# The last expert's two down products, placed and split differently

### What is the reference?

```python
topk_weight, topk_idx = jax.lax.top_k(scores, C)
xg = flat_x[topk_idx]
g = jnp.einsum('ecd,eid->eci', xg, Wg)
u = jnp.einsum('ecd,eid->eci', xg, Wu)
h = jax.nn.gelu(g, approximate=False) * u
eo = jnp.einsum('eci,edi->ecd', h, Wd)
eo = eo * topk_weight[..., None]
flat_out = jnp.zeros_like(flat_x).at[topk_idx.reshape(-1)].add(eo.reshape(-1, d))
```

### What was edited?

In the last expert's body, the down product of the expert before is done two eighths at a time in steps 0 to 3 and not at all in steps 4 to 7. `expert_out` of that expert moves from after the last body to step 4 of it. The last expert's own down product is done for the first half of the tokens over all 8 eighths, then for the second half, each half in a bank of its own (`ps_c` and `ps_t[0]`) and with a semaphore step of its own, and ScalarE waits for each half by itself. The number of matmuls, their shapes and the transfers are the same.

```diff
+        def out_half(e, ch):
+
+            if e == E - 1:
+                return (ps_dn[e % 2], ps_t[0])[ch][:, D * ch:D * ch + D], E + ch
+            return ps_dn[e % 2][:, D * ch:D * ch + D], e + 1
...
             def expert_out(e):
 
-                act.wait_ge(s_dn, e + 1)
                 act.wait_ge(s_idx, e + 1)
                 if e == 0:
                     act.wait_ge(s_out, 16 * B)
                 if e >= 2:
                     act.wait_ge(s_scat, 32 * (e - 1))
                 for ch in range(2):
-                    act.activation(eo[e % 2][:, ch, :], ps_dn[e % 2][:, D * ch:D * ch + D], ACT.Copy,
+                    place, ready = out_half(e, ch)
+                    act.wait_ge(s_dn, ready)
+                    act.activation(eo[e % 2][:, ch, :], place, ACT.Copy,
                                    scale=wt[:, e, 1, ch:ch + 1]).then_inc(s_eo, 1)
...
                     if i == 0 and e >= 2:
                         expert_out(e - 2)
+                    if i == 4 and e == E - 1:
+                        expert_out(e - 1)
                     if i in (2, 4, 6):
                         hidden_high(e, k, i // 2 - 1)
...
                 hidden_high(e, k, IC // 2 - 1)
-            for e in range(E - 2, E):
-                expert_out(e)
+            expert_out(E - 1)
...
+            def last_down(ch):
+
+                e, k = E - 1, (E - 1) % 2
+                if ch == 0:
+                    pe.wait_ge(s_eo, 2 * (e - 1))
+                else:
+                    pe.wait_ge(s_hid, IC * E)
+                to, _ = out_half(e, ch)
+                for i in range(IC):
+                    if ch == 0 and i % (IC // 2) == 0:
+                        pe.wait_ge(s_dlo, 2 * e + 1 + i // (IC // 2))
+                    if ch == 0 and i % 2 == 0:
+                        pe.wait_ge(s_h, IC // 2 * e + i // 2 + 1)
+                    j, at = i // (IC // 2), D * (i % (IC // 2))
+                    m = exact(to, h_hi[k][:, i, P * ch:P * ch + P], h_lo[k][:, i, P * ch:P * ch + P],
+                              d_hi[k][j][:, at:at + D], d_lo[k][j][:, at:at + D], i == 0, i == IC - 1)
+                m.then_inc(s_dn, 1)
...
                     m.then_inc(s_gu, 1)
-                    if not first:
+                    if last and k == 1:
+                        if i < IC // 2:
+                            down(e - 1, 1 - k, 2 * i)
+                            down(e - 1, 1 - k, 2 * i + 1)
+                    elif not first:
                         down(e - 1, 1 - k, i)
...
             experts(pe, body)
-            for i in range(IC):
-                down(E - 1, (E - 1) % 2, i)
+            for ch in range(2):
+                last_down(ch)
```

### Where does the old version spend its time?

The page is one execution under the profiler, slowest core; times in us unless marked ns, Lnnn a source line. Parts: engine busy times, 40 slices in busy tenths (PEclk is TensorE's granted clock), DMA queues, the critical chain, the costliest instruction groups (busy, mean ns, idle before and its releaser), DMA issues.

```text
span 794.1 us, 15193 instructions
## 1 busy us (share of the span) xinstructions
PE 726.4 (91%) x5368; PEld 583.5 (73%) x5368; DVE 606.3 (76%) x1411; ACT 495.1 (62%) x834; POOL 271.1 (34%) x274
## 2 busy tenths in 40 slices
PE   7689999999999999998679787899999999999993
PEld 5455565657565656565568677899999999999993
DVE  2587897788788787873577962988888888888760
ACT  1087888877886889884224211666676676667651
POOL 5626713453163700102233323133333333333313
PEclk8979999999999999999799998999999999999997
DMA  6574526522441411002500003776767777777512
GB/s 218 150 245 104 151 62 160 142 67 61 147 131 44 120 41 40 28 1 80 186 0 28 27 28 120 238 208 191 212 195 207 214 208 204 199 213 203 159 40 26
DMA packets 78718, 101.22 MB, mean 127 GB/s; under 512 B 5696, under 2 KB 55616, under 8 KB 78656
## 3 DMA queue, kind: packets, MB, share of 16 engines
q1 hardware_dynamic: 72512, 92.05, 38.7%
q0 software_dynamic: 6144, 8.39, 6.1%
HBM read 82.59 MB, written 17.83 MB: 126 GB/s over the span
## 4 chain that ended last, share of the span: by engine, by line
PE 72%; DVE 12%; issue 6%; POOL 3%; DMA 2%; ACT 2%; SPq 1%; DVEq 0%; ACTq 0%; POOLq 0%
PE ps_t L1175 9%; PE ps_u L1184 7%; PE ps_t L1240 7%; PE ps_t L1241 6%; PE ps_t L1242 6%; PE ps_s L1165 5%; PE ps_s L1358 4%; PE ps_s L1360 4%; PE ps_s L1359 4%; DVE sp L879 2%; PE ps_m L1204 2%; DVE pt L887 2%; PE ps_u L1240 2%; PE ps_u L1241 2%; PE ps_u L1242 2%
## 5 line engine op out<-in xcount | busy, mean ns | idle before, releaser
L716 ACT ACTIVATE sp<-sp,mn 128x512 f32<-128x512 f32 x256 | 180.2, 720 | 73.4 <-DVE mn L879 72.1
L879 DVE CUSTOM_DVE_ANT_0 sp<-ps_s,am 128x512 f32<-128x512 f32 x256 | 171.7, 686 | 59.9 <-PE ps_s L1165 59.2
L1175 PEld LDWEIGHTS ps_t<-ident,sp 128*128 128x128 f32 x1024 | 125.8, 142 | 52.9 <-issue 25.5
L1175 PE MATMUL ps_t<-ident,sp 128*128 128x128 f32 x1024 | 157.6, 277 | 7.4 <-DVE pt L887 3.2
L1240 PE MATMUL ps_t<-x_hi,w_hi 128*128 128x256 f32 x384 | 110.6, 288 | 2.9 <-DVE x_lo L1103 2.9
L1241 PE MATMUL ps_t<-x_lo,w_hi 128*128 128x256 f32 x384 | 107.9, 281 | 0.0
L1242 PE MATMUL ps_t<-x_hi,w_lo 128*128 128x256 f32 x384 | 107.7, 281 | 0.0
L1165 PE MATMUL ps_s<-ks,qs 96*128 96x512 bf16 x256 | 99.6, 390 | 3.7 <-DMA ks<-k_parts 3.3
L723 ACT ACTIVATE pt<-ps_t 128x512 f32<-128x512 f32 x160 | 93.6, 585 | 9.3 <-PE ps_u L1184 8.8
L687 POOL DMA_INDIRECT xg<-xn_rows,idx x32 | 37.8, 1182 | 174.1 <-DVE wt L1098 169.1
L846 ACT ACTIVATE gl<-ps_t 128x256 f32<-128x256 f32 x96 | 36.8, 383 | 70.2 <-PE ps_t L1242 69.4
(11 more groups left out here) (214 smaller groups left out, 1559.6 us busy)
## 6 DMA issues: line engine op xcount, KB each, us to landing
raw<-in_WgT SPq DMA_DIRECT2D x32, 512.0 KB, 4.0
raw<-in_WuT SPq DMA_DIRECT2D x32, 512.0 KB, 3.7
wd<-in_WdT SPq DMA_DIRECT2D x32, 512.0 KB, 4.4
q_stacks<-parts SPq DMA_DIRECT2D x48, 128.0 KB
qs<-q_stacks SPq DMA_DIRECT2D x16, 384.0 KB, 4.6
am<-in_adj SPq DMA_DIRECT2D x4, 1024.0 KB, 7.3
mk<-in_mask SPq DMA_DIRECT2D x16, 256.0 KB, 6.3
k_parts<-parts SPq DMA_DIRECT2D x24, 128.0 KB
```

Source lines behind the costliest of these rows:

```text
L716: act.activation(sp[u % SP_RING][:, :], sp[u % SP_RING][:, :], ACT.Exp, bias=mn[:, u % SP_RING:u % SP_RING + 1], scale=-1.0).then_inc(s_ex ...
L879: dve.tensor_tensor_reduce(sp[u % SP_RING][:, :], ps_s[u % 3][:, :], am[b % 2][:, qt, :], 1.0, LARGEST, ALU.add, ALU.min, mn[:, u % SP_RIN ...
L1175: i = pe.transpose(ps_t[s % 3][:, P * qt:P * qt + P], sp[(4 * h + qt) % SP_RING][:, P * kt:P * kt + P], ident[:, :])
```

### What were the times without the change?

| | before |
|---|---|
| median time of 3 runs | 794.88 us |
| time of the profiled execution | 795.88 us |
| its span in the trace | 794.1 us |
| TensorE busy | 726.4 us (91%) |
| VectorE busy | 606.3 us (76%) |
| ScalarE busy | 495.1 us (62%) |
| GpSimd busy | 271.1 us (34%) |
| mean granted TensorE clock | 0.967 |

### What did the forecast say?

TensorE was taken to set the pace until the last body ends, then output transfers; after the change, the last product: 780.85 plus 1.24 us gives about 782.1 against 784.52, a 2.4 us gain, hence 792.5 us, range 791.4 to 793.9.

### What happened to the run time?

The edit hardly moved the run time (-0.42%).

In one comparison on the same chips the kernel after took 792.27 us (median of 10 runs, 788.62 to 794.0) and the kernel before 795.74 us (10 runs, 791.69 to 796.59). The ratio is 0.9958, with a 95% interval of 0.9939 to 0.9977: faster by 0.42%, or 3.3 us, and between 1.8 and 4.9 us by the interval.

The account below looks back on a forecast made before the run.

Parts of the forecast that it names:

- The landing wait of the kernel before: Before expert 15's transfers: expert 14's second transfer lands at 782.40, while expert 15's product is done by 780.51, about 2 us earlier.
- Expert 14's scaling: In the last body, after step 4's gelu: moved from 775.53 to 770.9, with its transfers landed at 777.8.
- The stall of TensorE: In the first half of expert 15's product: about 0.35 us, as steps become shorter than the VectorE work queued in them.
- The second half's scaling: After the last product: the second half ends at 780.85, with expert 14 already landed, so the product sets the end.
- the step from the second half's scaling to its transfer: At the kernel's end: 1.24 us from 780.85, putting the second half's transfer at about 782.1, against 784.52.
- The way to the other side: In the last body's 1.42 us steps: ScalarE and VectorE work delays TensorE by over 4 us, ending about 797 us; slower: 0.02.
- The other doubt: At the kernel's end: a slower landing of the last transfer would leave a smaller gain, of some 1 us.

### Why was the prediction right?

The prediction was 792.5 us, a gain of 2.4 us from 794.88 us, for this reason: before the change, expert 15's output transfers had to wait until expert 14's had landed, and that wait ended later than expert 15's product; with expert 14's product earlier and expert 15's scaled by halves, only the product's own end would count. The time measured was 792.27 us against 795.74 us, and the part of the gain that the traces tie to the change is 2.64 us. That the time itself came within 0.3 us is in part luck: the kernel before was 0.86 us slower in the comparison than the 794.88 us that the forecast started from, and the medians lie 3.47 us apart, 1.1 us more than forecast, so that the two differences nearly cancel.

- **The main cause.** The kernel gained because the last transfer to the output now waits for nothing but the second half of the last product. It starts 22.56 us after the first gelu of the last body, against 25.20 us before. Both parts of the change are needed. With expert 14's product and scaling moved earlier and expert 15's left whole, the distance was 24.43 us (a gain of 0.77 us). With expert 15's split into halves and expert 14's left in its place it was 25.21 us (none), and with both 22.56 us (2.64 us). That the landing of expert 14 was the wait that hid the halves' gain is shown by two kernels that lack that wait and add expert 15 to a separate tensor: between them the same halves took the distance from 24.27 to 23.02 us.
- **The landing wait of the kernel before** was said to hold back a product that was ready about 2 us earlier. It did, but only 0.9 us of that could be had: GpSimd starts an expert's first transfer some 1.2 us after the scaling begins. Taking the wait away, with nothing else changed but the target of the last two transfers, gained 0.93 us.
- **Expert 14's scaling** was expected at 770.9 us, 11.6 us after the first gelu of the last body (759.32 us before); it came 11.64 us after it. Its transfers were issued by 774.66 us, 4.0 us before expert 15's first began, and no longer appear among the waits. The slowest of the last four transfers landed 3.8 us after its start, so expert 14's had landed by about 776.9 us.
- **The stall of TensorE** was put at 0.35 us, from VectorE's work queued in steps that shrank from 2.1 to 1.42 us. It came at the place that was named, behind the low part of the weights and the last hidden product, and cost 0.48 us: 0.41 us at the matmul that waited and 0.07 us at the next. The second half's scaling began 21.81 us after the first gelu of the last body, against the 780.85 - 759.32 = 21.53 us that was expected, a miss of 0.28 us. Of this the stall is 0.13 us; the other 0.15 us had arisen by the last gelu, which came 15.63 us after the first and was expected 774.8 - 759.32 = 15.48 us after it.
- **The term that was mis-sized** is the step from the second half's scaling to its transfer. It was taken as 1.24 us, from the first transfer of expert 14 before the change, and measured 780.91 - 780.16 = 0.75 us. The second transfer of an expert follows its scaling more closely than the first does: in the kernel after, 1.26 us passed for the first (778.67 - 777.41). This 0.49 us the right way outweighed the 0.28 us the wrong way, so the gain was 2.64 and not 2.42 us.
- **The way to the other side**, that ScalarE and VectorE, squeezed into shorter steps, would delay TensorE by over 4 us, cost only that one stall. The other doubt, a slower landing of the last transfer, didn't come either: from its start to the span's end 9.6 us passed before and 9.5 us after.
- **The rest of the measured difference.** The medians differ by 3.5 us, and the ratio stands for 3.3 us, with an interval of 1.8 to 4.9 us. The 2.64 us lie within it. What is above them is not traced to the change: in the two profiled executions 0.97 us had already arisen ahead of the last body.

The reason that expert 15's transfers must wait for expert 14's at all is that both add to rows of one output. The Trainium skill, DMA: Bandwidth & Descriptors, Rules for kernel authors, says that an accumulating DMA reads its destination and writes it back later, that another write in between is lost, and that one must wait for the earlier DMA's semaphore. No run here shows such a loss, since the two kernels without the wait wrote to a separate tensor. So this wait can be hidden behind other work, as the change does, but not dropped.

How much the second PSUM bank matters was not tried: no kernel computed the halves one after the other in a single bank.

### What carries over to other kernels?

When the last output of a kernel sits behind two waits, price each of them alone and expect the removal of one to give only the distance to the next: here the two parts gave 0.77 and 0.0 us alone and 2.64 us together. A serial chain of transfers at the end is shortened by finishing the second-to-last producer early, in time that the matrix engine has to spend anyway, and by splitting the last producer by output pieces rather than by steps of the sum, so that only one piece's transfer is exposed. Compare traces from a mark just ahead of the changed code rather than by their whole spans, when the program ahead of it varies by more than the effect.

### What did the runs show of the hardware?

- **GpSimd follows a release by 0.3 or by 0.8 us.** In the kernel after, its first transfer of expert 15, which waits on three semaphores (the scaling, the stored output and the landed transfers), started 0.79 us after its scaling ended: 778.67 - (777.41 + 0.47). The second, which waits on the scaling alone, started 0.28 us after it: 780.91 - (780.16 + 0.47). The Trainium skill, Perfetto Trace Analysis, Identifying Dependency Chains, says that an instruction that waits on several engines may have extra semaphore instructions put ahead of it with the further conditions. That fits the order of these two numbers, but the number of semaphores doesn't explain the 0.79 us. In the kernel before, the same first transfer stood behind the same three and started 0.27 us after the landing that released it: 782.67 - (778.63 + 3.77). With the landing wait left out, so behind two, it started 1.22 us after its scaling began (777.34 - 776.12), against 1.26 us (778.09 - 776.83) behind three with only expert 14's product moved. The cause is open.
- **The landing takes longer than the Trainium skill's fit.** The Trainium skill, DMA: Bandwidth & Descriptors, Anatomy of one DMA, fits a transfer that GpSimd issues as 2.0 us plus its bytes over 436 GB/s. For one half of 128 x 256 values in f32 (131,072 bytes) an estimate from that is 2.3 us. The indirect, accumulating transfer here landed 3.77 us after its issue began, and the measurement decides.
- **The program ahead of the change has more than one length.** From the first matmul on the routing probabilities to the first of expert 0 it took 96.0 us in the trace before (395.1 to 491.1) and 92.2 us in the kernel with only expert 14's product moved (395.0 to 487.2), though that code is the same in both. Among the six traces three took about 96 and three about 92 us. The cause is open. The runs of the kernel before spread over 4.9 us (791.69 to 796.59), and these two lengths would make up 4 us of that, but it isn't shown which length each of those runs had.
